# Light attention: values projected as 128 columns and split by DMA, reciprocal row sums spread by DMA, both value products together

### What is the reference?

```python
def _light_attn(x, ln_g, ln_b, qkv_w, out_w):          # x (4, 2048, 256), 8 heads of 64, windows of 64
    xn = _layernorm(x, ln_g, ln_b)
    q, k, v = split(xn @ qkv_w, 3)                      # 512 columns each, in heads
    # each window of 64 queries sees its own window and both neighbours
    sim = einsum('bhwid,bhwjd->bhwij', bq, look_around(k))
    sim = where(valid, sim, -max)
    attn = softmax(sim)
    out = einsum('bhwij,bhwjd->bhwid', attn, look_around(v))
    return out @ out_w

def _route(x, tok, num_tokens):                        # twice, 256 of 2048 tokens each
    s = einsum('bnd,d->bn', x, tok)
    scores = _coor_descent(s, eff_k)                   # 20 iterations
    return top_k(scores, num_tokens)

h = table[tokens] + bias
h = h + light_attn(norm(h)) + heavy_attn(routed tokens of norm(h))
h = h + ffn(norm(h))
```

### Which lines change?

Values are projected with the tokens as weights, 2 matmuls of 512 columns in place of 8 of 256 columns that fill 64 partitions each; the result goes to `vn`, and four DMAs split it into the layout that the value products read. The reciprocals go through DRAM: one DMA turns them, two spread each row over 64 partitions. `pe_rbc`, its ScalarE copy and the widening on VectorE are gone. Both value products stand together ahead of the second half's scores. The threshold search takes three bits in a step where it took two, so 10 steps in place of 15; the embedding takes 21 steps in place of 18, with its parts placed anew (not shown).

```diff
+        rden_rows = dram("rden_rows", [2, H, P])
...
-            rwide = st("rwide", [P, HC, P])
+            vn = st("vn", [P, 2, 2, HC * DH])
...
+            def sp_v(sp, n):
+                slot = (n - 1) % 4
+                sp.wait_ge(v_ev, n)
+                if n > 2:
+                    arrived_v(sp, n - 2)
+                if n > 3:
+                    sp.wait_ge(pv_done, n - 3)
+                for e in range(2):
+                    for w in range(2):
+                        sp.dma_start(vw[64 * e:64 * e + 64, 2 * slot + w, :, :].rearrange("p h d -> p (h d)"),
+                                     vn[64 * w:64 * w + 64, n % 2, e, :]).then_inc(v_in[n % 2], 16)
+            def sp_rden(sp, n):
+                sp.wait_ge(rden_done, n)
+                if n > 2:
+                    sp.wait_ge(rbc_in, 32 * (n - 2))
+                with nc.allow_non_contiguous_dma(reason="1024 reciprocals, turned on their way"):
+                    sp.dma_start(rden_rows[n % 2].rearrange("h p -> p h"), rden[:]).then_inc(rden_saved, 16)
+                sp.wait_ge(rden_saved, 16 * n)
+                if n > 1:
+                    sp.wait_ge(oT_ev, n - 1)
+                for l in range(2):
+                    src = rden_rows[n % 2].rearrange("(o c l) p -> l o c p", o=1, l=2)[l].broadcast_to([DH, HC, P])
+                    sp.dma_start(rbc[DH * l:DH * l + DH], src).then_inc(rbc_in, 16)
             def rows_of(tensor, first, count):
...
             def pe_v(pe):
-                for w in range(2):
-                    for c in range(DC):
-                        for e in range(2):
-                            i = nc.tensor.matmul(ps_b[64 * e:64 * e + 64, w * 256:(w + 1) * 256], xT[:, c, w * DH:(w + 1) * DH],
-                                                 wv[:, c, e], start=(c == 0), stop=(c == DC - 1))
+                for c in range(DC):
+                    i = nc.tensor.matmul(ps_b[:], xT[:, c, :], wv[:, c], start=(c == 0), stop=(c == DC - 1))
                 i.then_inc(v_done, 1)
...
-            def pe_rbc(pe):
-
-                for c in range(HC):
-                    i = nc.tensor.transpose(ps_b[:, c * P:(c + 1) * P], rwide[:, c, :], ident[:])
-                i.then_inc(rbc_done, 1)
...
-                def before_first():
-
-                    if past(g):
-                        pe.wait_ge(v_ev, upto(g + 1))
-                        if past(g - 1):
-                            pe.wait_ge(proj_ev, g - 1)
-                    pe.wait_ge(nmx_in, 2 * g + 1)
-
-                def before_second():
-
-                    if past(g):
-                        pe.wait_ge(ptA_ev, 2 * g)
-                        pe.wait_ge(ptB_ev, 2 * g)
-
                 if isinstance(g, int) and g == 0:
                     pe.wait_ge(k_ev, 2)
                 pe_sim(pe, k, 0)
...
                     pe.wait_ge(ptA_ev, 2 * g - 1)
                     pe.wait_ge(ptB_ev, 2 * g - 1)
                     pe_pT(pe, 1)
-
-                    pe.wait_ge(rden_done, g)
-                    pe.wait_ge(v_ev, upto(g + 2))
-                    pe_rbc(pe)
+                pe.wait_ge(xT_ev, upto(g + 3))
                 if qkv:
-
-                    pe.wait_ge(xT_ev, g + 3)
-                    pe_qk(pe, ps_a, 0, q_done, before_first)
-                else:
-                    pe.wait_ge(xT_ev, upto(g + 3))
-                    before_first()
+                    pe_qk(pe, ps_a, 0, q_done)
+                if extra and extra.pe_early:
+                    pe.wait_ge(v_ev, g + 2)
+                    extra.pe_early(pe).then_inc(early_done, 1)
+                pe.wait_ge(nmx_in, 2 * g + 1)
                 if past(g):
+                    arrived_v(pe, g)
+                    arrived_v(pe, upto(g + 1))
+                    if past(g - 1):
+                        pe.wait_ge(proj_ev, g - 1)
+                    pe.wait_ge(ptA_ev, 2 * g)
+                    pe.wait_ge(ptB_ev, 2 * g)
                     pe_pv(pe, (k + 3) % 4, 0)
+                    pe_pv(pe, (k + 3) % 4, 1)
                 pe_sim(pe, k, 1)
                 if qkv:
                     pe.wait_ge(q_ev, g + 3)
-                    pe_qk(pe, ps_a, HD, k_done, before_second)
-                else:
-                    before_second()
-                if past(g):
-                    pe_pv(pe, (k + 3) % 4, 1)
+                    pe_qk(pe, ps_a, HD, k_done)
+                    pe.wait_ge(v_ev, g + 2)
+                    if extra and extra.early_taken:
+                        pe.wait_ge(thr_ready, extra.early_taken)
+                    pe_v(pe)
                 if extra and extra.pe_mid:
                     pe.wait_ge(nmx_in, 2 * g + 2)
                     extra.pe_mid(pe).then_inc(mid_done, 1)
                 pe.wait_ge(exp_done, 2 * g + 1)
                 pe_pT(pe, 0)
-                if qkv:
-                    if past(g):
-                        pe.wait_ge(rbc_ev, g)
-                    pe_v(pe)
                 if past(g):
                     pe.wait_ge(oT_ev, g)
-
-                    pe.wait_ge(rden_done, g + 1)
                     if past(g - 1):
                         pe.wait_ge(proj_ev, g - 1)
                     pe_proj(pe, extra and extra.pe_proj)
...
+                if extra and extra.dve_mid:
+                    pe.wait_ge(ptA_ev, 2 * g + 1)
...
-            def act_rbc(act, n):
-                act.wait_ge(rbc_done, n)
-                nc.scalar.copy(rbc[:].rearrange("p c j -> p (c j)"), ps_b[:]).then_inc(rbc_ev, 1)
-
             def act_tile(act, g, k, extra=None, qkv=True, xt=True):
                 if past(g):
                     act_ptB(act, 2 * g, 1)
-                    act_rbc(act, g)
                 act_exp(act, 2 * g + 1, 0)
...
                     act_q(act, g + 3, (k + 2) % 4)
                 dve.wait_ge(exp_done, 2 * n)
-                nc.vector.reciprocal(rden[:], den[:]).then_inc(rden_in, 1)
-                dve.wait_ge(rden_in, n)
-                nc.vector.tensor_copy(rwide[:].rearrange("p c (e d) -> p (c e) d", e=2),
-                                      rden[:].rearrange("p (h o) -> p h o", o=1).broadcast_to([P, H, DH])).then_inc(rden_done, 1)
+                if past(n - 1):
+                    dve.wait_ge(rden_saved, 16 * (n - 1))
+                nc.vector.reciprocal(rden[:], den[:]).then_inc(rden_done, 1)
             def dve_v(dve, n, slot):
                 dve.wait_ge(v_done, n)
-                nc.vector.tensor_copy(vw[:, 2 * slot:2 * slot + 2, :, :].rearrange("p w h d -> p (w h d)"), ps_b[:]).then_inc(v_ev, 1)
+                if past(n - 2):
+                    arrived_v(dve, n - 2)
+                nc.vector.tensor_copy(vn[:, n % 2, :, :].rearrange("p e d -> p (e d)"), ps_b[:]).then_inc(v_ev, 1)
             def dve_oT(dve, n):
                 dve.wait_ge(pv_done, n)
-                dve.wait_ge(rbc_ev, n)
+                dve.wait_ge(rbc_in, 32 * n)
                 nc.vector.tensor_tensor(oT[:].rearrange("p (e u) j -> p e (u j)", e=2), ps_cd[:, :, D:2 * D],
                                         rbc[:].rearrange("p (e u) j -> p e (u j)", e=2), ALU.mult).then_inc(oT_ev, 1)
...
+                if past(g):
+                    dve_oT(dve, g)
                 dve_max(dve, 2 * g + 2, 1, mask)
                 if extra and extra.dve_2:
                     extra.dve_2(dve)
-                if past(g):
-                    dve_oT(dve, g)
-                dve_ptA(dve, 2 * g + 1, 0)
+                dve_rden(dve, g + 1)
+                if qkv:
+                    dve_v(dve, g + 3, (k + 2) % 4)
                 if extra and extra.dve_mid:
                     extra.dve_mid(dve)
-                dve_rden(dve, g + 1)
+                dve_ptA(dve, 2 * g + 1, 0)
                 if extra and extra.dve_3:
                     extra.dve_3(dve)
-                if qkv:
-                    dve_v(dve, g + 3, (k + 2) % 4)
                 if extra and extra.dve_4:
                     extra.dve_4(dve)
...
-            def search(i, two, at):
+            def search(i, at):
                 e = Extra()
-                e.pe_mid = lambda pe: pe_sum(pe, ps_mid, i + 1, cnt_in)
-
-                def decide(dve):
+                e.pe_early = lambda pe: pe_sum(pe, ps_b[:, 0:R], i + 1, cnt_in)
+                e.early_taken = i + 1
+                e.pe_mid = lambda pe: pe_sum(pe, ps_mid, i + 2, cnt_in)
+                e.pe_proj = lambda pe: pe_sum(pe, ps_d[:, END:END + R], i + 3, cnt_in)
+                def first(dve):
+                    dve.wait_ge(early_done, at + 1)
+                    dve_decide(ps_b[:, 0:R]).then_inc(v, 1)
+                    dve_next(dve, i)
+                def second(dve):
                     dve.wait_ge(mid_done, ITERS + at + 1)
                     dve_decide(ps_mid).then_inc(v, 1)
-                e.dve_mid = decide
-                e.dve_3 = lambda dve: dve_next(dve, i)
-                if two:
-                    e.pe_proj = lambda pe: pe_sum(pe, ps_d[:, END:END + R], i + 2, cnt_in)
```

(65 more changed lines are left out.)

### What did one profiled run look like?

How to read it: one execution, slowest core, us unless ns; L and a number is a source line. 1 busy time by engine, 2 the same in 40 slices (tenths; PEclk the granted TensorE clock), 3 DMA queues, 4 the chain that set the end, 5 groups by cost and what they waited for, 6 DMA issues and landing times. The chain is left out here.

```text
span 1474.3 us, 37856 instructions
## 1 busy us (share of the span) xinstructions
PE 1391.2 (94%) x15238; PEld 1027.6 (70%) x15238; DVE 868.9 (59%) x3341; ACT 742.2 (50%) x2091; POOL 276.6 (19%) x308
## 2 busy tenths in 40 slices
PE   5899999999999999999998997999889999999996
PEld 4677888888888888888887885455544644646444
DVE  5989888655656565565556444665454535545322
ACT  3767777677777776454544355354321311413212
POOL 6886000000000000000000043123360240510102
PEclk9999999999999999999999999999989999999998
DMA  6433222300000000000000112000040120320101
GB/s 197 144 117 121 66 72 92 104 13 13 12 10 13 13 13 9 13 13 9 14 13 9 11 45 76 20 8 23 24 83 8 57 57 0 84 30 4 53 0 57
DMA packets 54342, 63.41 MB, mean 43 GB/s; under 512 B 12576, under 2 KB 47776, under 8 KB 54048
## 3 DMA queue, kind: packets, MB, share of 16 engines
q1 hardware_dynamic: 46752, 41.68, 8.9%
q0 software_dynamic: 7424, 19.41, 5.9%
HBM read 34.84 MB, written 26.23 MB: 41 GB/s over the span
## 5 line engine op out<-in xcount | busy, mean ns | idle before, releaser
L271 PE MATMUL ps_a<-xT,wqkv 128*128 128x128 f32 x2048 | 269.5, 283 | 19.1 <-DVE mx L483 10.8
L444 ACT ACTIVATE prob<-prob,nmx 128x192 f32<-128x192 f32 x512 | 226.5, 444 | 111.7 <-DVE nmx L487 111.5
L271 PEld LDWEIGHTS ps_a<-xT,wqkv 128*128 128x128 f32 x2048 | 245.1, 194 | 31.1 <-issue 18.2
L483 DVE CUSTOM_DVE_ANT_0 prob<-ps_sim,masks 128x192 f32<-128x192 f32 x512 | 151.8, 352 | 109.2 <-issue 108.8
L1807 ACT ACTIVATE fgates<-fps_g,fbias 128x512 f32<-128x512 f32 x96 | 62.3, 686 | 243.0 <-PE fps_g L1751 125.6
L1740 PE MATMUL fps_g<-fxT,fw 128*128 128x512 f32 x384 | 170.3, 600 | 8.4 <-DVE fxT L1833 4.9
L1740 PEld LDWEIGHTS fps_g<-fxT,fw 128*128 128x128 f32 x384 | 73.1, 192 | 100.3 <-issue 95.1
L342 PE MATMUL ps_cd<-wo,oT 128*128 128x256 f32 x512 | 129.8, 397 | 8.8 <-issue 6.8
L1751 PE MATMUL fps_g<-fcT,fw 128*128 128x512 f32 x288 | 125.6, 592 | 0.0
L282 PE MATMUL ps_b<-wqkv,xT 128*64 128x256 f32 x1024 | 124.6, 385 | 0.0
L342 PEld LDWEIGHTS ps_cd<-wo,oT 128*128 128x128 f32 x512 | 93.3, 192 | 43.4 <-issue 32.1
(11 more groups left out here) (245 smaller groups left out, 2404.5 us busy)
## 6 DMA issues: line engine op xcount, KB each, us to landing
norm_rows<-h_wqo SPq DMA_DIRECT2D x16, 512.0 KB, 3.3
light_rows<-h_rows SPq DMA_DIRECT2D x16, 512.0 KB
out<-fy SPq DMA_DIRECT2D x32, 256.0 KB, 2.1
stage<-light_rows SPq DMA_DIRECT2D x61, 128.0 KB, 2.1
fw<-in_ffn_w SPq DMA_DIRECT2D x1, 2048.0 KB, 7.3
wqkv<-in_wqkv SPq DMA_DIRECT2D x3, 512.0 KB, 4.5
h_wkv<-in_table,idc POOLq DMA_INDIRECT x64, 3.7
h_wkv<-in_heavy_kv_w SPq DMA_DIRECT2D x1, 1024.0 KB, 5.0
```

The costliest lines, as they stand in the source:

```text
L271: i = nc.tensor.matmul(ps[:, m * P:(m + 1) * P], wqkv[:, c, col + m * P:col + (m + 1) * P], xT[:, c, :], start=(c == 0), stop=(c == DC - 1))
L444: i = nc.scalar.activation(prob[:, u, :, h, :], prob[:, u, :, h, :], ACT.Exp, bias=nmx[:, u, h:h + 1], scale=SCALE, accum_out=den[:, at:at ...
L483: i = nc.vector.tensor_tensor_reduce(prob[:, u, :, h, :], seen(e, l), mask, 1.0, -3.4e38, ALU.add, ALU.max, mx[:, u, h:h + 1])
```

### How long did it take before?

| | before |
|---|---|
| median of 3 runs | 1472.7 us (1472.6 to 1487.52) |
| the profiled execution | 1476.07 us, span 1474.3 us |
| TensorE busy | 1391.2 us (94%) |
| VectorE busy | 868.9 us (59%) |
| ScalarE busy | 742.2 us (50%) |
| mean granted TensorE clock | 0.987 |

### Faster or slower?

The edit cost 28.4% of the run time.

The changed kernel takes 1897.5 us (1889.88 to 1900.83) against 1474.4 us before; the ratio is 1.284, 95% interval 1.275 to 1.292. It is slower by about 423 us, where 32 us faster was forecast.

A forecast was written before the change was run, and what follows sets the result against it. TensorE was taken as the limit where the change acts. A gross gain of about 46 us less 14 us of losses gave about 32 us net, so 1441 us against 1474.4 us before, range 1426 to 1464 us.

The forecast's parts named there:

- some 8 us of room: Between reciprocals ready some 10 us into a 13 us step and their use 5.5 us into the next: about 8 us.
- the price of the write: Reciprocals' two DMAs in a row: scattered 1024 words 2.9 us, plain 128 KB 2.1 us; with issue 6 us.
- The way to the other side: Round trip 10 us or more delays scaled product; 1 us a tile lost, near 1490 us; slower by over 1%: 0.11.
- The transposes of the reciprocals: Four transposes leave TensorE's queue: 0.60 us a tile, 38 us in 64 tiles.
- The value projection: On TensorE, 1.95 us a tile becomes 1.82 us: 0.13 us less, 8 us over 66 tiles.
- The new order: Both value products wait for the second half's probabilities early in the step, behind VectorE's extras: 9 us of stalls.
- the 10.6 us of waits for the maxima: TensorE's waits for the maxima: some of 10.6 us may go, since q no longer waits for them half way.

### Why was the prediction wrong?

**The main cause.** The change writes 1024 reciprocals to DRAM as single words that are neighbours there, and waits for them before it spreads them. That write takes 11.9 us from its issue to the issue of the spread in the step that was looked at, 9.3 to 12.0 us from 330 to 650 us. The time rose from 1474 to 1897 us; with the same 4 KB written as 128 rows of 32 bytes and all else of the change kept (the turning is left out), the kernel took 1436.8 us, and with the 1024 words put 512 bytes apart (the division is left out) 1439.7 us. The trace of the change shows VectorE waiting 560 us for the spread reciprocals and SyncE 584 us for the write ahead of the spread.

**Why 12 us in a background transfer cost 6.8 us in every step.** The steps form a ring: reciprocals, write, spread, scaled product, second half's maxima, exponentials, next reciprocals. From the scaled product to the next write is 4.2 us (630.70 to 634.87). TensorE's own step is 12.95 us, measured where the trip is short. So write and spread together have 8.8 us before they set the step. The forecast counted some 8 us of room between the reciprocals of one step and their use in the next, so the room was about right. In the step that was looked at, write and spread took 15.5 us (615.15 to 630.70), and the step is 19.7 us. At 6.8 us in each of 64 steps that is 433 us, an estimate from one step, against the 461 us that the rows of 32 bytes gave back. With eight plain writes one after the other in place of the scattered one the step less the trip was 8.1 us, against 7.8 us in the change, and the kernel took 1982.6 us: the length of the trip is enough, whatever makes it long.

**The step that failed: the price of the write.** The forecast priced it by a row of single words in the profile of before, the lists of tokens that come out of DRAM into SBUF: 1024 words, 2.9 us. That row reads single words out of DRAM, neighbours there too (8 runs of 128); the change writes them. Write and spread together were put at 6 us and took 15.5 us: the write alone took 11.9 us, and the scaled product that waits for the spread started 3.6 us after the spread was issued (627.06 to 630.70). The same read still takes 2.9 us in the changed kernel. The way to the other side was named with the right mechanism (the scaled product late, the second maxima and exponentials sliding, the next reciprocals with them), but with a trip of 10 us it was said to lose 1 us a step. For that case the size is about right: with 10 us added to the other 4.2 us the ring would be 14.2 us, an estimated 1.2 us over TensorE's step. What failed is the price alone.

The Trainium skill's page "DMA: Bandwidth & Descriptors" states under "Rules for kernel authors" that a non-contiguous last dimension becomes one descriptor per element. The trace agrees in number (85,280 packets under 512 bytes after, 12,576 before, so 1,136 more a step, of which 1,024 are words). But the count is not what cost here: with the same 1024 words put apart there were 85,297 such packets, and the write took 2.84 us.

The same page says under "Anatomy of one DMA — SWDGE (gpsimd) path", of DMAs that GpSimd issues, that most of a DMA's fixed cost is the confirmation that the last byte has landed, and that a write to HBM can make it surprisingly long. The trace of this write, which SyncE issues, fits: the words moved from 616 to 617 us (DMA share 0.47, 4 GB/s), from 617 to 623 us the share was 0.00, and SyncE, which waited for the write issued at 615.15 us, went on only at 627.06 us. What passed in between no row shows.

**A second harm that the forecast did not have at all.** While such a write is under way, other work of the core is held up. With a scattered write to a spare tensor, behind the spreads and waited for by nobody, the kernel with rows of 32 bytes took 1760.8 us, 324 us more. TensorE stopped in the middle of groups of matmuls (158 us put down to issue, against 2.4 us). The four DMAs that split the values, issued behind the write, landed after 7.6 to 13.9 us instead of 3.9 to 5.1 us, and 22 of the 109 packets of the instruction queue took over 2.5 us, where none had taken over 1.7 us. The spreads, issued ahead of it, were mostly not late: the scaled product waited 33.8 us for them over the whole kernel and 258 us for signals that the trace puts down to TensorE or to no sender. In the change itself TensorE's waits for issue are 144 us (9 us before), and 33 of the 109 packets took over 2.5 us, but most of this runs alongside the wait for the write. The rest of a step is 8.9 us in the mean from 330 to 650 us, against 8.0 us with eight plain writes in the trip's place, so I estimate that the hold-up adds about 1 us a step to the ring there.

The Trainium skill's page "Runtime: NRT & Kernel Launch", section "Instruction fetch mechanics", says that each engine's sequencer fetches its instructions by a DMA queue of its own and that this is mostly hidden. The trace has such a queue (109 packets, 1.79 MB), and beside these writes its packets are slow. That the waits for issue are waits for these packets, and so not hidden, fits but is not shown.

**TensorE's clock fell too.** Between 623 and 627 us it was busy 1.59 of 4 us at a granted clock of 1.00; from 628 to 630 us the granted clock was 0.50, its level of 1.2 GHz, and the k projection took 3.33 us where the q projection just before had taken 2.05 us. Over 330 to 630 us the granted clock fell from 1.00 to 0.88. I take this to follow from the waits: with a short trip the clock was back at 1.00 there, and TensorE is no part of the ring above.

**What held.** With a short trip the kernel takes 1436.8 us, near the 1441 us that were forecast. That is in part luck, since the terms missed in both directions:
- The transposes of the reciprocals were to give 38 us. The kernel with them put back in place of the trip took 1448.1 us, so they cost about 11 us. Without them TensorE waits 9 us longer for the tokens that ScalarE copies out and 5 us longer for the split values; the other 13 us are not accounted for.
- The value projection was to save 0.13 us a step; with the transposes put back it takes 1.88 us (113.0 us for 240 records, 4 a step) where it took 1.95 us, so 0.07 us.
- The new order was thought to cost 9 us in stalls ahead of the value products. They came: 10.8 us of waits for the probabilities with the transposes put back. Yet all of the change but the trip is worth 28 us (1448.1 against 1476.6 us), for most of which the forecast had no term. Between the profiled executions (spans of 1474.3 and 1437.5 us) about 17 us of gain show in the projection: 8.6 us less busy time (129.8 to 121.2 us) and 8 us less idle ahead of it (8.8 to 0.8 us). Of that idle time 1.2 us were waits for the widened reciprocals; 6.8 us are put down to issue, and why they went is not shown. Another 5 us of busy time show in q and k (249.4 to 244.3 us), and the 10.6 us of waits for the maxima ahead of them are gone, as the forecast allowed; waits for the tokens, 13.1 us where they were 1.2 us, took their place.

Open: how close two words may be before the write becomes slow, what passes between the moving of its words and its completion, and whether TensorE stops for want of instructions while it is under way.

### What carries over to other kernels?

Price a DMA by a row of the same direction, target and layout: single words read from DRAM in 2.9 us said nothing of single words written to neighbouring places there, which took 11.9 us. Where many words must go to DRAM, longer rows (1.41 us) or words put apart (2.84 us) are worth a try; no run here did so and still delivered the reciprocals turned, and reading words back that lie apart was not priced. And before a wait is called covered, follow it round: if the work behind it feeds the next one of the same kind, what counts is the whole ring against the length of a step. Here 8.8 us of a 13 us step were free for write and spread, and a forecast of 6 us left no room to be wrong by a factor of two.

### What did the runs show of the hardware?

- 4 KB from SBUF to DRAM, waited for, issue to next issue: 1.41 us as 128 rows of 32 bytes side by side, 2.84 us as 1024 words 512 bytes apart, 11.91 us as 1024 words side by side.
- After such a write of neighbouring words is issued, DMAs issued behind it landed 7.6 to 13.9 us after their own issue (3.9 to 5.1 us without it), packets of the instruction queue took up to 4.6 us (at most 1.7 us without it), and TensorE stood until 10.5 us after the write's issue, although the write's words had moved within about 1 us.
- 1024 single words read from neighbouring places in DRAM landed in 2.9 us in the kernel whose write of as many took 11.9 us.
